# Squeezing the x2 steps into three visits, routing one visit sooner, and making slot one-hots tile by tile

### What does this kernel compute?

```python
def ffn(x):                                   # 4 experts, each row uses one of them
    idx = argmax(softmax(x @ Wg + bg))
    h = gelu(x @ W1[idx] + b1[idx])           # 128 -> 512
    return h @ W2[idx] + b2[idx]              # 512 -> 128

def attention(x):
    q, k, v = x @ Wq.T, x @ Wk.T, x @ Wv.T
    qp, kp = elu(q @ proj) + 1, elu(k @ proj) + 1
    return (qp @ (kp.T @ v)) / (sum(qp) + 1e-8)

x = x + 0.5 * ffn(layernorm(x))
x = x + attention(layernorm(x))
out = x + 0.5 * ffn(layernorm(x))
```

### What was edited?

The four x2 steps are worked at visits 4, 4, 5 and 6 instead of 4, 5, 6 and 7, and the second routing (`HOT1`) starts at visit 7 instead of 8. Within passes 1 and 2 `counts` and the whole of `inverse` stand behind `up` of their visit, `inverse` at the fifth visit of the routing instead of the fourth, and `route_src` of pass 2 moves to the front of that visit's VectorE work. The slot one-hots are written by twelve operations of one tile each, which add the negative slot of the partition to the lane number and compare with zero, instead of three operations of four tiles that compare two broadcast operands. Scatters, statistics and norms are put at other visits to suit. The diff:

```diff
--- before.py
+++ after.py
@@ -207,7 +207,8 @@
 
 
         NORM_LATE = (-5, -4, -3, -2, -1, 0, 1, 1, 2, 3, 4, 5, 6, 7, 8, 9)
-        NORM_EARLY = (-5, -4, -3, -2, -1, 0, 0, 1, 1, 2, 2, 3, 4, 5, 7, 9)
+        NORM_MID = (-5, -4, -3, -2, -1, 0, 0, 1, 1, 2, 2, 3, 4, 5, 7, 9)
+        NORM_EARLY = (-5, -4, -3, -2, -1, 0, 0, 1, 1, 2, 2, 3, 4, 5, 6, 6)
 
         def groups_of(ph, v):
 
@@ -223,7 +224,7 @@
 
         def norms_of(ph, v):
             def at(p):
-                return NORM_EARLY if p in (1, 2) else NORM_LATE
+                return (NORM_LATE, NORM_MID, NORM_EARLY, NORM_LATE)[p]
             return ([(ph, t) for t in range(T) if at(ph)[t] == v and (ph, v) != (0, 0)] +
                     [(ph + 1, t) for t in range(T) if ph + 1 < 2 * B and at(ph + 1)[t] + V == v])
 
@@ -267,17 +268,17 @@
                     for v, e in zip(range(lo, V), values)]
 
         UP_LEAD, RES_LEAD, SLAB_LEAD = 3, 2, 5
-        HOT0, HOT1 = 4, 8
+        HOT0, HOT1 = 4, 7
         FIRST0, FIRST1 = HOT0 + 4, HOT1 + 4
         TURNS = (9, 12, 15)
 
 
-        VAR_AT = ((7, 11, 15), (7, 12, 15))
+        VAR_AT = ((7, 11, 15), (10, 12, 15))
         SCALED_AT = ((10, 13, 16), (11, 14, 16))
 
         def stats_of(ph, v):
-            if ph == 1 and 8 <= v <= 12:
-                return range(GS, 2 * GS + 1) if v == 12 else ()
+            if ph == 1 and 8 <= v <= 13:
+                return {10: range(4, 7), 11: (7,), 13: (8, 9)}.get(v, ())
             return range(v - NE, T) if v == V - 1 else (v - NE,) if v >= NE else ()
 
 
@@ -452,8 +453,12 @@
                 o = ph - 1
                 if ph < B and v == V - 1:
                     pow_la(ph, NG - 1)
-                if ph > 0 and 4 <= v < 4 + NG:
-                    pow_lb(o, v - 4)
+                if ph > 0 and v == 4:
+                    pow_lb(o, 0)
+                if ph == 2 and v == 4:
+                    scatter(0, 0)
+                if ph > 0 and 4 <= v < 3 + NG:
+                    pow_lb(o, v - 3)
                 if ph < B and v in VAR_AT[ph]:
                     pow_la(ph, VAR_AT[ph].index(v))
 
@@ -472,9 +477,8 @@
 
             EARLY0, NEXT0, NEXT1 = 8, V - FIRST0, 3 * (V - FIRST1) // 2
 
-            SCATTERS = {v: (v - 4,) for v in range(4, 12)}
-            DONE0, PAIRS1 = 8, 10
-            LAST1 = 2 * (V - FIRST1)
+            SCATTERS = {5: (1,), 6: (2,), 7: (3,), 8: (4,), 9: (5,), 10: (6,)}
+            DONE0, PAIRS1 = 7, 10
 
             pow_front(0, 0)
             pow_front(0, 1)
@@ -495,20 +499,20 @@
                 attention_pow(0, v)
             for v in range(V):
                 s = V + v
-                if v != FIRST1:
+                if v not in (FIRST1, FIRST1 + 1):
                     attention_pow(1, v)
                 begun(s)
                 if v + NEXT0 < T:
                     gather(0, 1, v + NEXT0)
-                if v == HOT1 + 2:
+                if v == HOT1 + 1:
                     place_tiles(2)
                 if v >= FIRST1:
                     gather_first(1, 0, s, v - FIRST1)
-                if v == FIRST1:
+                if v in (FIRST1, FIRST1 + 1):
                     attention_pow(1, v)
             for v in range(V):
                 s = 2 * V + v
-                if v <= FIRST1:
+                if v < FIRST1:
                     begun(s)
                 if v + NEXT1 < T:
                     gather(1, 0, v + NEXT1)
@@ -520,13 +524,8 @@
                 if v >= FIRST1:
                     gather(1, 1, 2 * (v - FIRST1), columns=2 * P)
                     gather(1, 1, 2 * (v - FIRST1) + 1, columns=2 * P)
-            gather(1, 1, LAST1, columns=2 * P)
-            gather(1, 1, LAST1 + 1, columns=2 * P)
-            for t in range(DONE0, T, 2):
-                scatter(0, t, columns=2 * P)
-                scatter(0, t + 1, second=True)
-            for t in range(T):
-                scatter(1, t, second=(t % 2 == 1 or t > PAIRS1), columns=2 * P)
+            for k, (b, t) in enumerate([(0, t) for t in range(DONE0, T)] + [(1, t) for t in range(T)]):
+                scatter(b, t, second=(k % 2 == 1 or (b, t) > (1, PAIRS1)), columns=2 * P)
             eng.wait_ge(s_scatter, 16 * B * T)
 
 
@@ -654,10 +653,11 @@
                                                 lane_f[:, 0:T].unsqueeze(1).to_broadcast([P, T, T]), ALU.is_equal))
 
             def route_hots(r):
-                for c in range(0, hots_of(r) * GS, GS):
-                    rt["sl"].done(eng.tensor_tensor(SL[:, c:c + GS, :],
-                                                    slot_i[:, c:c + GS].unsqueeze(2).to_broadcast([P, GS, P]),
-                                                    lane_b[:, :].unsqueeze(1).to_broadcast([P, GS, P]), ALU.is_equal))
+                need(eng, rt["neg"], r)
+                for t in range(hots_of(r) * GS):
+                    n = eng.tensor_scalar(SL[:, t, :], lane_b[:, :], nslot[:, t:t + 1], 0.0, ALU.add, ALU.is_equal)
+                    if t % GS == GS - 1:
+                        rt["sl"].done(n)
 
             def visit_tables(f, b):
                 e_no = exp_no[:, 1:NE, 0]
@@ -844,13 +844,17 @@
                         la_z(o, NG - 1, NG)
                     if v == 3:
                         la_gt(o)
-                    if 4 <= v < 4 + NG:
-                        lb_x2(o, v - 4)
+                        la_kv(o)
+                    if v == 4:
+                        lb_x2(o, 0)
+                        lb_x2(o, 1)
+                    if v in (5, 6):
+                        lb_x2(o, v - 3)
                 r = (0, 1) if ph == 0 else (1, ph - 1)
                 hot_at = HOT0 if ph == 0 else HOT1
                 if ph < B + 1 and v == hot_at + 2:
                     route_hots(ph + 1)
-                if ph < B and v == hot_at + 4:
+                if ph < B + 1 and v == hot_at + 4:
                     route_src(*r)
                 if ph == 0 and v == 0:
                     norm(0, 5)
@@ -877,15 +881,11 @@
                         la_features(o, 0, NG - 1)
                     if v == 1:
                         la_z(o, 0, NG - 1)
-                    if v == 3:
-                        la_kv(o)
                 if ph < B + 1:
                     if v == hot_at:
                         route_hot(*r)
                     if v == hot_at + 1:
                         route_slots(*r)
-                    if ph == 2 and v == hot_at + 3:
-                        route_src(*r)
                     if v == hot_at + 5:
                         visit_tables(*r)
                         visit_masks(*r)
@@ -1087,11 +1087,11 @@
                     if v == 3:
                         la_q(o)
                         la_fold(o)
-                    if 4 <= v < 4 + NG:
-                        lb_num(o, v - 4)
-                if ph < B + 1 and v == hot_at + 2:
+                    if v in (4, 5, 6):
+                        lb_num(o, (0, 2, 3)[v - 4])
+                if ph == 0 and v == hot_at + 2:
                     counts(ph + 1)
-                if ph < B and v == hot_at + 4:
+                if ph == 0 and v == hot_at + 4:
                     inverse(ph + 1, 2, 4)
                 if s + UP_LEAD < 2 * B * V:
                     up(s + UP_LEAD)
@@ -1108,8 +1108,14 @@
                         la_sum(o, 2, 4)
                     if v == 3:
                         la_kv(o)
-                if ph < B + 1 and v == hot_at + 3:
-                    inverse(ph + 1, 0, 4 if ph == 2 else 2)
+                    if v == 4:
+                        lb_num(o, 1)
+                    if v == hot_at + 2:
+                        counts(ph + 1)
+                    if v == hot_at + 4:
+                        inverse(ph + 1, 0, NG)
+                if ph == 0 and v == hot_at + 3:
+                    inverse(ph + 1, 0, 2)
 
 
         @block.scalar
```

### What does the profiler show before the change?

The page is one execution under the profiler, slowest core; times in us unless marked ns, Lnnn a source line. Parts: engine busy times, 40 slices in busy tenths (PEclk is TensorE's granted clock), DMA queues, the critical chain, the costliest instruction groups (busy, mean ns, idle before and its releaser), DMA issues. The chain is left out here.

```text
span 245.7 us, 6286 instructions
## 1 busy us (share of the span) xinstructions
PE 212.4 (86%) x1740; PEld 198.1 (81%) x1740; DVE 159.8 (65%) x641; ACT 127.7 (52%) x406; POOL 161.3 (66%) x226
## 2 busy tenths in 40 slices
PE   8989499778999999999889899997784946599993
PEld 7979389778999878899889879896784836499993
DVE  3798533699879896988887797968662131334432
ACT  1425156566665766456746875455542332457660
POOL 7324888846786871541377886897888888535564
PEclk9999959999999999999999999999799799579999
DMA  4997499763653623356039434367038433235411
GB/s 109 387 283 187 151 318 318 238 157 129 204 185 135 209 81 121 118 203 263 3 117 323 166 102 129 123 229 297 23 108 321 153 106 143 77 148 196 151 35 43
DMA packets 28454, 41.69 MB, mean 170 GB/s; under 512 B 7795, under 2 KB 14851, under 8 KB 28422
## 3 DMA queue, kind: packets, MB, share of 16 engines
q1 hardware_dynamic: 24448, 34.24, 39.5%
q0 software_dynamic: 3072, 6.82, 10.4%
q10 hardware_dynamic: 902, 0.23, 0.4%
HBM read 9.41 MB, written 6.82 MB: 66 GB/s over the span
## 5 line engine op out<-in xcount | busy, mean ns | idle before, releaser
L1141 ACT ACTIVATE hT<-U,slab 128x128 f32<-128x128 f32 x304 | 86.9, 371 | 65.3 <-PE U L966 53.8
L966 PE MATMUL U<-hT_in,slab 128*128 (+1 forms) x608 | 87.6, 290 | 4.5 <-ACT hT_in L1135 4.4
L977 PE MATMUL DN<-W,hT 128*128 (+1 forms) x608 | 86.0, 287 | 0.0
L966 PEld LDWEIGHTS U<-hT_in,slab 128*128 128x128 f32 x608 | 78.8, 202 | 6.8 <-issue 6.0
L977 PEld LDWEIGHTS DN<-W,hT 128*128 128x128 f32 x608 | 77.9, 201 | 1.1 <-issue 0.8
L430 POOL DMA_INDIRECT G<-rows,src x64 | 63.0, 985 | 15.2 <-issue 10.2
L731 DVE SCALAR_TENSOR_TENSOR G<-DN,mask,G 128x128 f32 (+1 forms) x76 | 26.5, 348 | 48.0 <-PE DN L977 27.4
L442 POOL DMA_INDIRECT out_dram<-G x32 | 31.7, 991 | 18.5 <-DVE G L731 15.3
L416 POOL MEMSET rest<- 128x512 f32 (+1 forms) x79 | 35.8, 454 | 9.4 <-DVE G L731 3.9
L957 PE MATMUL TR<-ident,xn 128*128 128x128 f32 x64 | 15.9, 300 | 17.4 <-DVE xn L707 9.4
L1135 ACT ACTIVATE hT_in<-TR 128x128 f32<-128x128 f32 (+1 forms) x44 | 14.4, 327 | 28.8 <-PE TR L957 16.2
(11 more groups left out here) (159 smaller groups left out, 219.4 us busy)
## 6 DMA issues: line engine op xcount, KB each, us to landing
slab<-W SPq DMA_DIRECT2D x76, 322.0 KB
rows<-G SPq DMA_DIRECT2D x8, 288.0 KB, 2.1
rows<-X SPq DMA_DIRECT2D x4, 512.0 KB, 9.6
X<-in_L_attn_x_dram SPq DMA_DIRECT2D x4, 256.0 KB, 6.5
X<-in_L_attn_x_dram SPq DMA_DIRECT2D x2, 512.0 KB, 8.7
W<-in_L_ffn_W_dram SPq DMA_DIRECT2D x1, 1024.0 KB, 11.4
W<-in_L_ffn_W_dram SPq DMA_DIRECT2D x4, 256.0 KB
G<-rows,src POOLq DMA_INDIRECT x64, 3.4
```

Of the source, the lines that this page charges most:

```text
L966: i = eng.matmul(U[s % 3][:, c * P:(c + 1) * P], slab[s % NSLAB][:, c * P:(c + 1) * P], hT_in[ph % 2][:, bass.ds(v * P - expert_at[s], P)] ...
L977: i = eng.matmul(DN[s % 2][:, 0:D], hT[s % NHT][:, c * P:(c + 1) * P], W2[:, bass.ds(expert_at[s] + c * NE * D, D)], start=(c == 0 and not ...
L1141: i = eng.activation(hT[s % NHT][:, c * P:(c + 1) * P], U[s % 3][:, c * P:(c + 1) * P], ACT.Gelu, bias=slab[s % NSLAB][:, F + c:F + c + 1])
```

### How long did it take before?

| | |
|---|---|
| median of 3 runs | 250.53 us (248.24 to 251.63) |
| profiled execution | 247.42 us, span 245.7 us |
| TensorE matmul | 212.4 us, 86% |
| GpSimd | 161.3 us, 66% |
| VectorE | 159.8 us, 65% |
| ScalarE | 127.7 us, 52% |
| granted TensorE clock, mean | 0.951 |

### What was expected?

TensorE, busy 86% of the span, was taken to set the pace. Gains of 1.7 + 0.5 + 0.5 + 1.5, about 4 us of 250.5, gave 246.3 us, range 240.5 to 251.

### Did it help?

New time over old: 1.010, so slower.

The changed kernel takes 250.46 us (median of 17 runs, 248.89 to 254.62) against 248.79 us of the kernel before (17 runs, 245.96 to 251.95). The ratio is 1.010, 95% interval 1.007 to 1.014, so about 2.5 us of 249 are lost. Runs of different experiments were not always taken side by side: the kernel before was measured again with each group of them, and its median was 248.38 us with the first four and 246.14 us with the last three. Passes are counted here from the first to the fourth (`ph` 0 to 3), visits by `v` from 0.

The account below looks back on a forecast made before the run.

Parts of the forecast that it names:

- half a microsecond of gain: Second pass: the wait for the one-hots shrinks less than in the third, since TensorE had more to do; 0.5 us.
- The wait of 1.7 us for the one-hots should go: Third pass's routing: TensorE's idle time ahead of the inverse matmuls should go, about 1.7 us.
- The source table comes 1.7 to 2.5 us sooner: Third pass's routing: the table comes that much sooner in absolute time, and the sixteen gathers, begun at 176.67 us, likewise.
- the squeezed x2 visits, together with dear one-hots: Both middle passes: one-hots near 0.3 us each take 3.6 us, VectorE ends last; about 252 us. Slower by over 2%: 0.08.
- Twelve small operations, some 0.15 us each: Slot one-hots on VectorE: twelve 128x128 bf16 operations estimated at 1.8 us in all, against 2.27 for the three.
- half microsecond of gain in the opening routing: Opening routing, which nothing covers: the cheaper twelve one-hots save about 0.5 us.
- The slow stretch gives back 1.5 us, since the gathers start sooner: Slow stretch behind the third pass's routing: earlier gathers give back another 1.5 us, but no more.
- The 11.7 us lost there: Behind the third pass's routing: TensorE loses about 11.7 us, said to be most of what it loses.
- only 1.4 us more for GpSimd: After the sixteen gathers: nine instead of eight scatters are left to GpSimd, some 1.4 us more by estimate.

Follow-up runs that it names:

- the first four: Changed kernel with norm moved, 249.73 us; with x2 steps unsqueezed, 250.39; with old one-hots, 255.07; kernel before with norm misplaced, 253.79.
- the last three: Without scatters after the last gathers: changed kernel, 242.29 us; changed kernel with norm at visit 8, 239.02; kernel before, 239.42.

### Why was the prediction wrong?

The forecast was 246.3 us (range 240.5 to 251), about 4 us under the 250.5 of three runs of the kernel before. The changed kernel's 250.46 us lie inside that range, but over 17 runs the kernel before takes 248.79 us, and the change moved the other way: a ratio of 1.010, about 2.5 us slower.

**The main cause of the loss** is one step that the change left where it was. The norm of the second pass's last tile stood at visit 9. The change brought the routing one visit forward, so that the slot one-hots came to visit 9 as well, ahead of that norm in VectorE's order. TensorE idled 4.21 us in front of the transpose of that tile, and then ran for 4.7 us at a granted clock of 0.64. The second pass, for which the forecast had counted half a microsecond of gain, took 58.20 us instead of 54.24 in the profiled executions, while the other three passes together took 1.2 us less.

Three things show that it is the norm. In the traces of eight kernels the second pass takes 54.24 to 54.66 us where the norm is ahead of the one-hots and 57.86 to 58.57 where it is behind them. With the scatters that trail the last gathers left out, which shortens the late stretch, moving that norm to visit 8 took the changed kernel from 242.29 us to 239.02, so it costs 3.3 us there. And the kernel before, given a norm behind the one-hots (with the counts moved too, so that the routing need not wait), took 253.79 us, a ratio of 1.035, interval 1.011 to 1.060. The rest of the change is worth nothing that can be told from zero: the kernel before without its trailing scatters took 239.42 us, though it leaves out eight of them and the changed kernel nine. The prediction did not look at what else stood at the visits that the routing moved to.

What is not shown is that the full kernel gets its loss back. With all scatters and the norm moved it took 249.73 us, interval 0.996 to 1.038 of the kernel before. In that execution the second pass was short again, 54.52 us, but the first pass took 1.89 us and the third 2.46 us more than in the changed kernel, with a granted clock of 0.72 in a part of each where the changed kernel had 1.00. The first pass is not touched by the move; why the third was longer stays open.

The fall of the clock after the idle time is what the Trainium skill's page "TensorE: Matmul & The Clock Gate", Part 1 on the clock gate, leads one to expect: there an idle array falls back to 1.2 GHz. The trace agrees: behind the gap of 4.21 us eight `up` matmuls took 1.77 us, against 1.14 us in the kernel before.

**"The wait of 1.7 us for the one-hots should go."** It did go as such: the sixteen inverse matmuls of the third pass run in one piece. But TensorE now waited at other places just ahead of them, 1.38 us for rows that VectorE finishes and 1.10 us behind a copy of ScalarE, so the wait was moved more than removed. The third pass as a whole took 61.21 us instead of 62.07, a gain of 0.86 where 1.7 were counted, in one pair of profiled executions.

**"The source table comes 1.7 to 2.5 us sooner."** This is the step of the prediction that failed. The source table lets the gathers of the last pass begin, and the first of them came at 179.49 us instead of 176.67, 2.82 us later. The prediction took an earlier place in the program for an earlier time, and let nothing ahead of it grow. But the second pass ended 3.51 us later, because of the norm; counted from there, the first gather came 0.69 us sooner, less than half of the 1.7 to 2.5.

The prediction named the squeezed x2 visits, together with dear one-hots, as the way to a slower kernel. Between 96.9 and 110.4 us, the second pass's x2 visits, TensorE is busy 13.50 of 13.50 us in both kernels, so it has no free time there in which a step could come sooner. With the x2 steps back at four visits the kernel stood at the same time at visit 10, 117.29 against 117.11 us, and took 250.39 us. So the squeeze shows neither loss nor gain beyond the noise, though the routing stayed at its earlier visit in that run.

**"Twelve small operations, some 0.15 us each."** The prediction gave no row for this figure, and its half microsecond of gain in the opening routing was not there: the twelve took 2.46 us in the opening, against 2.31 us for the three large ones. In the other three routings they took 2.56, 2.40 and 2.74 us, against 2.28, 2.31 and 2.27. Most of the twelve do start only 0.16 us apart, but in each routing one or more of them last 0.5 to 1.0 us instead of 0.24; what holds those up is not shown. The Trainium skill's page "VectorE: DVE Perf Modes", in the section on the errata with a fixed extra latency per instruction, gives a measured fixed term of about 150 cycles; with 128 elements at four a cycle and 0.96 GHz that makes an estimate of 0.19 us for one. The trace does not match it closely: an undisturbed operation lasts 0.24 us, and the next starts 0.16 us behind its start.

**"The slow stretch gives back 1.5 us, since the gathers start sooner."** That this stretch loses much was right: in 30 us of the kernel before TensorE had 18.28 us of work. The 11.7 us lost there are about a third of the 33 us that TensorE idles in the whole kernel, though, and not most of them. The stretch gave nothing back: from the first gather to the finish of visit 5 of the fourth pass it took 42.91 us before and 42.89 after. That its length hangs on GpSimd was half seen. The prediction let the nine leftover scatters count only 1.4 us more for GpSimd, and did not see that visits stay slow as long as the dense run of gathers and scatters lasts. With the leftover scatters out, the slow visits (3.7 us each near the end) ended with the last gather at 203 us, and the changed kernel's time fell to 242.29 us. Since this dense run of transfers starts with the source table, a late first gather carries on: in the two profiled executions it was 2.82 us late and the last visit 2.80 us. The two did not agree so well everywhere; with the norm moved alone the first gather was 1.04 us later than before and the last visit 3.39 us.

What stays open: why the visits are slow while GpSimd issues transfers so densely, and why the three old one-hot operations, put into the changed kernel, made 255.07 us of it.

### What carries over to other kernels?

When a step is moved in a program that each engine runs in order, list what stands at its new place on that engine, and who waits for it: one short operation of 0.34 us behind 2.40 us of one-hots cost ten times its own length. An earlier place in a program is an earlier time only if nothing ahead of it gets longer, so sum the stretches in front of it as well: here the second pass ended 3.51 us later and the first gather with it. When a late stretch varies in length by some microseconds, shorten it alike in all kernels that are compared, and compare the length of each pass in the traces: the price of an earlier change shows then, 3.3 us here, which the time of the full kernel hid.

### What was not expected of the hardware?

Gathers and scatters that GpSimd issues 1.3 to 1.6 us apart, with little rest between them, go with visits of 3.7 us and more instead of 1.8 to 2.0. The engines are not full there: in the changed kernel without its trailing scatters, between 184 and 196 us, TensorE is busy 6.75 us of 12 at a granted clock of 1.00, VectorE 3.49 and ScalarE 3.10. Between 196 and 204 us of the same execution the granted clock is 0.57 and TensorE is busy 7.17 us of 8, so the clock has a share in the last of the slow visits. Without eight of these transfers the kernel before took 239.42 us against 246.14 in the same group of runs (ratio 0.975). The changed kernel without nine took 242.29 us, 0.989 of the kernel before in that group; with them its ratio was 1.010. In the second pass, sixteen gathers on average 2.0 us apart left five of the six visits from its visit 14 on at 1.8 to 1.9 us; they differ from the later ones in more than their spacing. Which signal or port is slowed is not shown by any run.
